# The rows of a small added product are kept twice, in two strips of partitions, and its two halves read one copy each

## The chip, the cores and the metric

The kernel runs on one core of a Trainium2 chip. The metric is the device time of one execution in microseconds (us); lower is better. The engines of a core run side by side and wait for one another by semaphores: TensorE (PE for its products, PEld for its weight loads), VectorE (DVE), ScalarE (ACT), GpSimd (POOL) and SyncE (SP), which here only issues transfers.

## The reference, cut to what matters

Two layers work on x of 4 x 512 tokens of 512 numbers. The first is a gated expert layer chosen by token id; the change does not touch it. The second is a feed-forward layer with quantised operands:

```
def bitlinear158(x, w, b):
    xq = act_quant(rms_norm(x))       # per token: whole numbers of -128..127 times a scale
    wq = weight_quant(w)              # -1, 0, 1 times one scale
    return jnp.einsum('bsd,od->bso', xq, wq) + b
h = jax.nn.silu(bitlinear158(x, w1, b1))      # w1: 2048 x 512, b1: 2048, "the first bias"
h = jax.nn.gelu(h, approximate=False)
h = layer_norm(h, ln_g, ln_b)
return bitlinear158(h, w2, b2)                # w2: 512 x 2048
```

and x + ffn(layernorm(x)) is returned. The kernel computes z = xq wq^T in whole numbers, adds b1 divided by the token's scale a1, and lets ScalarE multiply by a1 inside the SiLU: a1 * (z + b1 / a1). The products b1 * (1 / a1) are made by TensorE too, with b1 and 1 / a1 each cut into bf16 parts: six pairs of parts, hence a product with K = 6 rows.

## The kernel before, in words

The 2048 tokens are sorted by expert into 16 tiles of 128 tokens. Every engine has its own stream of instructions, written out by hand in the order in which it runs; nothing is scheduled by a tool.

The expert layer takes steps i = 0 to 20, and the rounding, cutting and transposing of w1 and w2 lies among these steps. The transposes of the weights are transfers on SP's queue (line 336), eight pieces for w1, then eight for w2. Between the two sets SP copies the first bias into `b1_rows`, six rows of 2048 numbers, with one transfer per row (line 345). TensorE waits for all of them before the first product of the second layer.

The inverse scales: DVE works out 1 / a1 of eight tiles at a time and cuts them into parts; TensorE transposes them into six rows (`inverse_rows`, line 1102); DVE copies these rows from PSUM to `inv_rows[h]` (`evacuate_inverses`, line 866), once for tiles 0 to 7 in step 17, once for tiles 8 to 15 after the last step, right ahead of the pair loop.

The second layer of one tile t:

- `first_half(t, h)`, h = 0, 1: TensorE fills two of the four PSUM banks of z, 8 products of 128 x 128 by 128 x 512 (line 1115), and then adds the bias to each bank with one K = 6 product (line 1119): weights `inv_rows`, 6 x 128, moving `b1_rows`, 6 x 512. This pair of K = 6 products is called **the bias pair** below; there are 32 of them, two per tile. It may start when ScalarE has emptied the same banks of the tile before.
- ScalarE: SiLU of each half (line 545), GELU (line 597), the sum of squares for the variance (line 603), later another sum of squares (line 610). SiLU and GELU need a table load between them.
- DVE: `centre` (lines 957 and 962), `scale_shift` (line 969), `largest` (line 973), small scales, `output` (line 993), and `evacuate_q2` (line 952), which empties the bank of a transpose.
- POOL: powers (lines 452, 458), quantising (line 462), stores (line 466).
- TensorE: `transpose_q2` (16 transposes, line 1182) and `second_product` (16 products, line 1189).

Tiles go in pairs A = 2n, B = 2n + 1 through a loop n = 0 to 7. TensorE has done the first halves of tiles 0 to 3 ahead of the loop ((t, h) means first half h of tile t); in pair n < 6 its order is: first_half(A+4, 0), transpose A, first_half(A+4, 1), transpose B, second product of A, both first halves of B+4, second product of B. DVE's order in a pair is centre A, centre B, evacuate_q2(B-2), scale_shift A, output A-2, scale_shift B, largest and scales of A, then of B, output B-2, evacuate_q2(A).

Of the kernel before, what the change touches and what calls it, by code (L numbers as in the profile page):

```python
# [19 lines left out]
BF16 = mybir.dt.bfloat16  # L20
# [5 lines left out]
P = 128  # L26
# [5 lines left out]
T = TOKENS // P  # L32
# [15 lines left out]
def build(nc, x, itok, ctx, w1, b1, ln_g, ln_b, w2, b2, out):  # L48
# [7 lines left out]
    with stack:  # L56
        def sb(name, shape, dt):
            return stack.enter_context(nc.sbuf_tensor(name, shape, dt))

        def sem(name):  # L60
            return stack.enter_context(nc.semaphore(name))
# [35 lines left out]
        h_buf = sb("h_buf", [P, 2 * D], F32)  # L97
        h32 = h_buf[:, 0:D]
        h_half = h_buf[:, D:2 * D].bitcast(F16).rearrange("p (h d) -> p h d", h=2)
        silu1 = sb("silu1", [P, D], F32)  # L100
# [1 line left out]
        g_half = sb("g_half", [P, 2, D], F16)  # L102
        gT = sb("gT", [P, 2 * D], F16)
        q_row = sb("q_row", [P, 2, D], F32)
        inv_first = sb("inv_first", [6, T // 2 * P], BF16)


        slot_w = g32[:, 0:3 * E * UNITS].rearrange("p (f e j) -> p f e j", f=3, e=E)
# [66 lines left out]
        b1_s = sb("b1_s", [T, 3, P], BF16)  # L175
# [19 lines left out]
        def wq(n):  # L195
            if n < 2:
                return wq_first[:, n, :]
            at = (n - 2) * PIECE // 2 if n < PIECES else n * PIECE // 2
            return w_raw[0][:, at:at + PIECE // 2].bitcast(F16)

        b1_rows = h_buf[:, :].bitcast(BF16)[0:6, :]
        inv_rows = [inv_first[:, :], silu1[:, :].bitcast(BF16)[0:6, :]]


        ctf = ct[:, :].bitcast(F32)
# [13 lines left out]
        def bank(n, k=1):  # L221
            return ps[:, n * 512:(n + k) * 512]
# [6 lines left out]
        ps_a = bank(7).bitcast(BF16)  # L229
# [30 lines left out]
        ln_g_in, ln_b_in, b1_rows_in = sem("ln_g_in"), sem("ln_b_in"), sem("b1_rows_in")  # L260
        res_ok = [sem(f"res_ok{m}") for m in range(4)]
        a1_step, a1_ok, tra, inv_rows_ok = (sem(n) for n in ("a1_step", "a1_ok", "tra", "inv_rows_ok"))
# [30 lines left out]
        def after(eng, s, v):  # L293
            if v > 0:
                eng.wait_ge(s, v)
# [22 lines left out]
        @block.sync  # L318
        def _(sp):
            sp.dma_start(tok_i[:, :], tok_v).then_inc(tok_in, 16)  # L320
            sp.dma_start(b1_f[:, :], b1.rearrange("(t p) -> t p", p=P)).then_inc(b1_in, 16)
            for e in range(E):
                sp.dma_start(ctx_raw.rearrange("p (e c k) -> p e c k", e=E, c=KD)[:, e],
                             ctx[e].rearrange("(c p) k -> p c k", p=P)).then_inc(ctx_in[e], 16)
            sp.wait_ge(x_head, 16 * (HEAD - 2))
            sp.dma_start(w_raw[1].rearrange("p (c f) -> p c f", f=F), w2_v).then_inc(w_in[1], 16)
            sp.wait_ge(chi_ok, E)
            sp.wait_ge(clo_ok, E)
            sp.dma_start(w_raw[0].rearrange("p (c d) -> p c d", d=D), w1_v).then_inc(w_in[0], 16)

            def weight_T(n):
                w, k = divmod(n, PIECES)
                sp.wait_ge(wq_ok, n + 1)
                if w == 1 and k == 6:
                    sp.wait_ge(wT_in[0][0], 16 * PIECES // 2)
                sp.dma_start_transpose(halves[:, n * PIECE:(n + 1) * PIECE].rearrange("p (n r) -> p n r", r=P),
                                       wq(n)).then_inc(wT_in[w][2 * k // PIECES], 16)

            for n in range(PIECES):
                weight_T(n)  # L340
            sp.wait_ge(b1_step, 5)
            sp.wait_ge(hlo_ok, T)
            sp.wait_ge(trh, T)
            for r, part in enumerate((0, 1, 2, 0, 1, 0)):
                sp.dma_start(b1_rows[r:r + 1, :].rearrange("a (t p) -> a t p", p=P),
                             b1_s[:, part, :].rearrange("t (a p) -> t a p", a=1)).then_inc(b1_rows_in, 16)
            for n in range(PIECES, 2 * PIECES - 2):
                weight_T(n)
            sp.wait_ge(mm1, UNITS)
            sp.dma_start(g_bc, ln_g.rearrange("(a d) -> a d", a=1).broadcast_to([P, F])).then_inc(ln_g_in, 16)  # L350
            weight_T(2 * PIECES - 2)
            sp.wait_ge(mm2, UNITS)
            sp.dma_start(b_bc, ln_b.rearrange("(a d) -> a d", a=1).broadcast_to([P, F])).then_inc(ln_b_in, 16)
            weight_T(2 * PIECES - 1)
            for p in range(2):
                sp.wait_ge(stored[p], 16 * PAIRS)
# [273 lines left out]
        def _(dve):  # L630
# [232 lines left out]

            def evacuate_inverses(h):
                dve.wait_ge(tra, h + 1)
                nc.vector.tensor_copy(inv_rows[h], ps_a[0:6, :]).then_inc(inv_rows_ok, 1)

            def evacuate_q(j):
                dve.wait_ge(trq, j + 1)
# [2 lines left out]
            def step(i):  # L872
# [28 lines left out]
                if i == FIRST_INV + 2:  # L901
                    evacuate_inverses(0)
# [93 lines left out]
            inverses(1)  # L996
            inverse_rests(1)
            evacuate_inverses(1)
            dve.wait_ge(ln_g_in, 16)
            for n in range(PAIRS):  # L1000
# [23 lines left out]
        def _(pe):  # L1024
# [6 lines left out]
            for c in range(T):  # L1031
                last = nc.tensor.matmul(ps_inv, one_row[:, c, :], one_tok[:, c, :], start=(c == 0), stop=(c == T - 1))
# [66 lines left out]
            def inverse_rows(h):  # L1099
                pe.wait_ge(a1_ok, h + 1)  # L1100
                for n in range(T // 2):
                    last = nc.tensor.transpose(ps_a[0:6, n * P:(n + 1) * P], a1s[:, h * T // 2 + n, :], ident_bf[:, :])
                last.then_inc(tra, 1)

            def first_half(t, h):
                if t == 0 and h == 0:
                    for part in range(2):
                        pe.wait_ge(wT_in[0][part], 16 * PIECES // 2)
                    pe.wait_ge(b1_rows_in, 6 * 16)
                pe.wait_ge(q1T_ok, t + 1)  # L1110
                after(pe, act_ok, 2 * (t - 1) + h + 1)
                pe.wait_ge(inv_rows_ok, 1 if t < T // 2 else 2)
                for n in (2 * h, 2 * h + 1):
                    for k in range(KD):
                        nc.tensor.matmul(bank(n), q1T[:, t * D + k * P:t * D + (k + 1) * P],  # L1115
                                         w1T[:, n * 4:(n + 1) * 4, k, :], start=(k == 0), stop=False)
                at = t % (T // 2) * P
                for n in (2 * h, 2 * h + 1):
                    last = nc.tensor.matmul(bank(n), inv_rows[2 * t // T][:, at:at + P],  # L1119
                                            b1_rows[:, n * 512:(n + 1) * 512], start=False, stop=True)  # L1120
                last.then_inc(z_ok, 1)

            def first_product(t):
                for h in range(2):
                    first_half(t, h)

            def step(i):
# [42 lines left out]
                if i == UNITS - 1:  # L1170
                    first_half(0, 0)
                if i == UNITS:
                    first_half(0, 1)
# [20 lines left out]
            first_half(1, 1)  # L1194
            first_product(2)
            inverse_rows(1)
            pe.wait_ge(inv_rows_ok, 2)
            first_product(3)
            for part in range(2):
                pe.wait_ge(wT_in[1][part], 16 * PIECES // 2)  # L1200
# [38 lines left out]
```

## Time and profile before

| | |
|---|---|
| three timed runs | 370.4, 370.74 and 374.17 us, median 370.74 us |
| the profiled execution | 374.25 us, of which the span from the first to the last instruction is 372.5 us |
| PE, DVE, ACT, POOL busy | 80%, 80%, 74%, 58% of the span |
| PE clock granted, mean | 0.953 of full speed |
| the 256 products of line 1115 | 64.9 us busy, 399 ns each |
| the 64 products of line 1119 | 20.0 us busy, 10.4 us on the first `inv_rows` and 9.6 us on the second |

Busy times are those of the records: products overlap in the engine, so that a record is longer than the distance from one start to the next. "Idle before" is the time for which an engine had nothing running, and the name behind the arrow is what ended it; "issue" is written where the profile names nothing. Times of rows are from the start of the span.

### The profile page before, as it was taken

To read this page: it belongs to the slowest core of one execution; us is meant where nothing else is said; L and a number is where in the kernel's file an instruction comes from. 1 tells how busy PE (TensorE), PEld (TensorE's weight loads), DVE (VectorE), ACT (ScalarE), POOL (GpSimd) and SP (SyncE) were. 2 spreads that over 40 slices of the span, in tenths; PEclk is the share of its full clock that TensorE was granted. 3 is DMA by queue.
4 is the path that set the end of the run, shared out by engine and by line. 5 is a ranking of instruction groups with operands and counts; after the bars stand their busy time and mean duration, and the time that the engine had idled before them with its cause. 6 is when DMAs were issued, how large, how long until landed. Compare 5 with 4: busy or idle time off the path is not lost.

```text
span 372.5 us, 6155 instructions
## 1 busy us (share of the span) xinstructions
PE 296.3 (80%) x1802; PEld 146.7 (39%) x1802; DVE 298.6 (80%) x507; ACT 275.7 (74%) x302; POOL 216.0 (58%) x262
## 2 busy tenths in 40 slices
PE   0338769999989989988964879989898989887283
PEld 0225445445545544444321333435253434333141
DVE  5769765479998898999738797798989898999921
ACT  3755864999886668566587997798989999895300
POOL 2461375546776898578407547456565747477622
PEclk9999989999999999999995987999999999999659
DMA  6916869100051089379970000000010000000001
GB/s 240 304 49 227 339 241 351 61 3 0 2 96 20 14 136 136 59 131 168 268 113 0 3 0 30 28 28 30 21 39 0 29 30 28 28 30 28 29 30 56
DMA packets 26959, 31.90 MB, mean 86 GB/s; under 512 B 17952, under 2 KB 17968, under 8 KB 26160
## 3 DMA queue, kind: packets, MB, share of 16 engines
q1 hardware_dynamic: 22256, 18.92, 18.4%
q0 software_dynamic: 4672, 12.59, 13.8%
q8 instruction: 17, 0.28, 0.3%
q14 instruction: 14, 0.11, 0.1%
HBM read 23.09 MB, written 4.19 MB: 73 GB/s over the span
## 4 chain that ended last, share of the span: by engine, by line
PE 54%; DVE 18%; issue 12%; POOL 8%; ACT 5%; DVEq 1%; POOLq 0%; ACTq 0%
PE ps L1081 16%; PE ps L1115 13%; PE ps L1189 12%; PE ps L1182 4%; PE ps L1119 4%; DVE stage L969 2%; PE ps L1045 2%; PE ps L1064 2%; POOL stage L443 2%; POOL h_buf L435 2%; DVE q_row L899 1%; DVE halves L763 1%; DVE pair_s L973 1%; POOL stage L462 1%; ACT gT L560 1%
## 5 line engine op out<-in xcount | busy, mean ns | idle before, releaser
L1115 PE MATMUL ps<-halves,q1T 128*128 128x512 f16 x256 | 64.9, 399 | 18.7 <-issue 10.7
L1189 PE MATMUL ps<-halves,stage 128*128 128x512 f16 x256 | 59.8, 389 | 1.2 <-DVE stage L952 1.2
L1081 PE MATMUL ps<-ct,hT 128*128 x228 | 56.7, 386 | 4.8 <-issue 2.9
L1081 PE MATMUL ps<-ct,gT 128*128 x228 | 53.0, 382 | 3.7 <-ACT gT L560 2.8
L466 POOL DMA_INDIRECT out_dram<-ct,gidx x16 | 27.9, 1746 | 37.1 <-DVE ct L993 36.0
L1115 PEld LDWEIGHTS ps<-halves,q1T 128*128 128x128 f16 x256 | 24.2, 101 | 53.3 <-issue 30.7
L545 ACT ACTIVATE stage<-ps,a 128x1024 f32<-128x1024 f32 x32 | 34.6, 1105 | 9.8 <-PE ps L1119 9.7
L969 DVE SCALAR_TENSOR_TENSOR stage<-stage,pair_s,ct 128x2048 f32<-128x2048 f32 x16 | 37.5, 2342 | 1.2 <-POOL pair_s L452 1.2
L962 DVE SCALAR_TENSOR_TENSOR stage<-stage,pair_s,hT 128x2048 f32<-128x2048 f32 x16 | 37.7, 2354 | 0.6
L1189 PEld LDWEIGHTS ps<-halves,stage 128*128 128x128 f16 x256 | 24.7, 100 | 32.5 <-issue 5.3
L603 ACT ACTIVATE ct<-stage,pair_s 128x2048 bf16<-128x2048 f32 x16 | 32.0, 2000 | 6.5 <-DVE pair_s L957 6.2
L973 DVE TENSOR_REDUCE pair_s<-stage 128x1 f32<-128x2048 f32 x16 | 36.4, 2276 | 0.0
L462 POOL TENSOR_SCALAR stage<-stage,pair_s 128x2048 f32<-128x2048 f32 x16 | 31.6, 1978 | 6.7 <-DVE pair_s L985 5.9
L610 ACT ACTIVATE ct<-stage 128x2048 bf16<-128x2048 f32 x16 | 30.5, 1909 | 5.9 <-DVE stage L969 5.9
L1081 PEld LDWEIGHTS ps<-ct,gT 128*128 128x128 f16 x228 | 22.2, 98 | 27.5 <-issue 6.5
L1081 PEld LDWEIGHTS ps<-ct,hT 128*128 x228 | 21.8, 99 | 28.5 <-issue 10.1
L560 ACT ACTIVATE gT<-ps 128x1024 f16<-128x1024 f16 x19 | 19.3, 1016 | 18.4 <-PE ps L1045 18.3
L597 ACT ACTIVATE stage<-stage 128x2048 f32<-128x2048 f32 x16 | 30.5, 1905 | 0.1
L1182 PE MATMUL ps<-ident,stage 128*128 128x128 f16 x256 | 18.7, 231 | 12.3 <-POOL stage L462 10.9
L952 DVE TENSOR_SCALAR stage<-ps 128x2048 f16<-128x2048 f16 x16 | 19.5, 1221 | 11.1 <-PE ps L1182 11.1
L431 POOL TENSOR_SCALAR q_row<-q_row,qmul 128x512 f32<-128x512 f32 x16 | 15.8, 986 | 16.2 <-DVE qmul L934 16.2
L385 POOL DMA_INDIRECT x_slots<-in_x_dram,gidx x16 | 16.5, 1032 | 13.8 <-DVE gidx L692 9.0
(174 smaller groups left out, 582.2 us busy)
## 6 DMA issues: line engine op xcount, KB each, us to landing
stage<-in_L_ffn_w_dram SPq DMA_DIRECT2D x2, 4096.0 KB, 14.4
stage<-in_ctx_dram SPq DMA_DIRECT2D x4, 1024.0 KB, 9.1
x_slots<-in_L_ffn_b_dram POOLq DMA_DIRECT2D x4, 1024.0 KB, 10.0
hT<-in_L_ffn_ln_g_dram SPq DMA_DIRECT2D x1, 1024.0 KB, 5.4
ct<-in_L_ffn_ln_b_dram SPq DMA_DIRECT2D x1, 1024.0 KB, 6.6
x_slots<-in_x_dram,gidx POOLq DMA_INDIRECT x16, 3.7
out_dram<-ct,gidx POOLq DMA_INDIRECT x16, 3.5
halves<-stage SPq DMA_TRANSPOSE x14, 4.2
```

The source lines that it names most:

```text
L462: nc.gpsimd.tensor_scalar(q2[p], nrm[p], qmul2[:, p:p + 1], MAGIC + HALF_BITS, ALU.mult, ALU.add).then_inc(q2_ok, 1)
L545: nc.scalar.activation(hid[p][:, part], ps_z[:, part], ACT.Silu, scale=a1[:, t:t + 1]).then_inc(act_ok, 1)
L597: nc.scalar.activation(hid[p], hid[p], ACT.Gelu, accum_out=hsum[:, p:p + 1]).then_inc(gelu_ok, 1)
L603: nc.scalar.activation(squares, hid[p], ACT.Square, bias=negmu[:, p:p + 1], accum_out=ssq[:, p:p + 1]).then_inc(ssq_ok, 1)
L610: nc.scalar.activation(squares, nrm[p], ACT.Square, accum_out=ssr[:, p:p + 1]).then_inc(ssr_ok, 1)
L962: nc.vector.scalar_tensor_tensor(nrm[p], hid[p], negmu[:, p:p + 1], g_bc, ALU.add, ALU.mult).then_inc(cen_ok, 1)
L969: nc.vector.scalar_tensor_tensor(nrm[p], nrm[p], rstd3[:, p:p + 1], b_bc, ALU.mult, ALU.add).then_inc(nrm_ok, 1)
L973: nc.vector.tensor_reduce(am2[:, p:p + 1], nrm[p], AX.X, ALU.max, apply_absolute_value=True).then_inc(am2_ok, 1)
L1081: last = nc.tensor.matmul(dst, lhsT(a * KD + k), ct[:, bass.ds(off + (b * KD + k) * D, D)], start=(n == 0 and k == 0), stop=(n == 2 and k ...
L1115: nc.tensor.matmul(bank(n), q1T[:, t * D + k * P:t * D + (k + 1) * P], w1T[:, n * 4:(n + 1) * 4, k, :], start=(k == 0), stop=False)
L1182: last = nc.tensor.transpose(ps_t2[:, k * P:(k + 1) * P], q2_half[p][:, k * P:(k + 1) * P], ident[:, :])
L1189: last = nc.tensor.matmul(ps_o[p], q2T[p][:, k * P:(k + 1) * P], w2T[:, k, :], start=(k == 0), stop=(k == KF - 1))
```

## The change

The six rows of the bias and of the inverses are stored twice, in partitions 0 to 5 and in partitions 32 to 37. SP therefore issues 12 row transfers instead of 6, at the same place of its queue; DVE makes two copies instead of one in each `evacuate_inverses`; the semaphores' counts are doubled. In a bias pair the product of the first bank reads partitions 0 to 5, and that of the second bank partitions 32 to 37. No engine's order changes otherwise, and the sizes of all products stay.

```
-        inv_first = sb("inv_first", [6, T // 2 * P], BF16)
+        inv_first = sb("inv_first", [38, T // 2 * P], BF16)
...
-        b1_rows = h_buf[:, :].bitcast(BF16)[0:6, :]
-        inv_rows = [inv_first[:, :], silu1[:, :].bitcast(BF16)[0:6, :]]
+        b1_rows = h_buf[:, :].bitcast(BF16)[0:38, :]
+        inv_rows = [inv_first[:, :], silu1[:, :].bitcast(BF16)[0:38, :]]
...
             for r, part in enumerate((0, 1, 2, 0, 1, 0)):
-                sp.dma_start(b1_rows[r:r + 1, :].rearrange("a (t p) -> a t p", p=P),
-                             b1_s[:, part, :].rearrange("t (a p) -> t a p", a=1)).then_inc(b1_rows_in, 16)
+                for at in (r, 32 + r):
+                    sp.dma_start(b1_rows[at:at + 1, :].rearrange("a (t p) -> a t p", p=P),
+                                 b1_s[:, part, :].rearrange("t (a p) -> t a p", a=1)).then_inc(b1_rows_in, 16)
...
             def evacuate_inverses(h):
                 dve.wait_ge(tra, h + 1)
-                nc.vector.tensor_copy(inv_rows[h], ps_a[0:6, :]).then_inc(inv_rows_ok, 1)
+                for at in (0, 32):
+                    nc.vector.tensor_copy(inv_rows[h][at:at + 6, :], ps_a[0:6, :]).then_inc(inv_rows_ok, 1)
...
-                    pe.wait_ge(b1_rows_in, 6 * 16)
+                    pe.wait_ge(b1_rows_in, 12 * 16)
...
-                pe.wait_ge(inv_rows_ok, 1 if t < T // 2 else 2)
+                pe.wait_ge(inv_rows_ok, 2 if t < T // 2 else 4)
...
                 for n in (2 * h, 2 * h + 1):
-                    last = nc.tensor.matmul(bank(n), inv_rows[2 * t // T][:, at:at + P],
-                                            b1_rows[:, n * 512:(n + 1) * 512], start=False, stop=True)
+                    row = n % 2 * 32
+                    last = nc.tensor.matmul(bank(n), inv_rows[2 * t // T][row:row + 6, at:at + P],
+                                            b1_rows[row:row + 6, n * 512:(n + 1) * 512], start=False, stop=True)
...
-            pe.wait_ge(inv_rows_ok, 2)
+            pe.wait_ge(inv_rows_ok, 4)
```

## Rows read from the trace of the kernel before

**Rows 1.** The page's chain that ended last, shares of the span by line.
```profile
PE ps L1081 16%; PE ps L1115 13%; PE ps L1189 12%; PE ps L1182 4%; PE ps L1119 4%; DVE stage L969 2%; PE ps L1045 2%; PE ps L1064 2%; POOL stage L443 2%; POOL h_buf L435 2%; DVE q_row L899 1%; DVE halves L763 1%; DVE pair_s L973 1%; POOL stage L462 1%; ACT gT L560 1%
```

**Rows 2.** Busy time by windows: two turns of the pair loop, evacuate_q2(A) to evacuate_q2(A).
```profile
core 0: us, PE busy (x) PEld busy (x) DVE busy (x) ACT busy (x) POOL busy (x), PEclk, DMA share, GB/s
...
255.63:275.67 20.04, 18.32 (x105) 8.10 (x104) 18.72 (x20) 18.71 (x19) 12.54 (x13) 1.00 0.08 28
315.75:334.73 18.98, 16.08 (x94) 7.09 (x92) 18.63 (x21) 17.64 (x19) 11.46 (x13) 1.00 0.08 28
```

**Rows 3.** Timeline (start, length, count, [idle before <- releaser]): DVE, evacuate_q2(A), n = 0 to 2.
```profile
211.93 1.22 DVE L952 TENSOR_SCALAR stage<-ps 128x2048 f16<-128x2048 f16 x1 [2.20 <-PE ps L1182]
...
235.59 1.22 DVE L952 TENSOR_SCALAR stage<-ps 128x2048 f16<-128x2048 f16 x1 [2.51 <-PE ps L1182]
...
255.63 1.22 DVE L952 TENSOR_SCALAR stage<-ps 128x2048 f16<-128x2048 f16 x1 [0.96 <-PE ps L1182]
```

**Rows 4.** Timeline, TensorE, the second half of pair n = 2.
```profile
264.03 1.89 PE L1115 MATMUL ps<-halves,q1T 128*128 128x512 f16 x8 [1.72 <-issue]
...
274.03 0.60 PE L1119 MATMUL ps<-h_buf,silu 6*128 6x512 bf16 x2
274.57 1.07 PE L1182 MATMUL ps<-ident,stage 128*128 128x128 f16 x16
```

**Rows 5.** Timeline, ScalarE, the same stretch.
```profile
262.81 2.12 ACT L545 ACTIVATE stage<-ps,a 128x1024 f32<-128x1024 f32 x2
...
276.99 2.00 ACT L603 ACTIVATE ct<-stage,pair_s 128x2048 bf16<-128x2048 f32 x1 [0.67 <-DVE pair_s L957]
```

**Rows 6.** Timeline in narrow windows: a bias pair and its neighbours, instruction by instruction.
```profile
253.47 0.59 PE L1115 MATMUL ps<-halves,q1T 128*128 128x512 f16 x2
253.68 0.38 PE L1115 MATMUL ps<-halves,q1T 128*128 128x512 f16 x1
253.99 0.39 PE L1119 MATMUL ps<-h_buf,silu 6*128 6x512 bf16 x1
...
254.00 0.09 PEld L1119 LDWEIGHTS ps<-h_buf,silu 6*128 6x128 bf16 x1
...
254.22 0.37 PE L1119 MATMUL ps<-h_buf,silu 6*128 6x512 bf16 x1
...
254.53 1.07 PE L1182 MATMUL ps<-ident,stage 128*128 128x128 f16 x16
```

**Rows 7.** Timeline, ahead of the pair loop: the waits around the copied inverses.
```profile
166.14 1.90 PE L1081 MATMUL ps<-ct,hT 128*128 x8 [1.00 <-DVE g L918]
...
184.37 0.40 PE L1096 MATMUL ps<-ident,q_row 128*128 128x128 f16 x4 [0.31 <-POOL q_row L431]
...
187.13 1.11 ACT L545 ACTIVATE stage<-ps,a 128x1024 f32<-128x1024 f32 x1 [1.85 <-PE ps L1119]
...
192.34 0.68 DVE L866 COPY silu<-ps 6x1024 bf16<-6x1024 bf16 x1 [5.48 <-PE ps L1102]
192.95 0.13 DVE L957 TENSOR_SCALAR pair_s<-pair_s 128x1 f32<-128x1 f32 x1
...
200.34 3.57 PE L1115 MATMUL ps<-halves,q1T 128*128 128x512 f16 x8 [8.04 <-ACT stage L545]
```

**Rows 8.** SP's issues and TensorE's first use (timeline); the page's landing time.
```profile
154.31 4.96 SPq L345 DMA_DIRECT2D h_buf<-b_s  x6
159.31 15.73 SPq L336 DMA_TRANSPOSE halves<-stage  x6
...
172.28 1.89 PE L1115 MATMUL ps<-halves,q1T 128*128 128x512 f16 x8
...
h_buf<-b_s SPq DMA_DIRECT2D x6, 4.0 KB, 2.0
```

**Rows 9.** Windows and timeline where the granted clock was halved in pair n = 0.
```profile
221.47:228.29 6.82, 6.82 (x17) 1.72 (x15) 6.68 (x8) 5.05 (x6) 3.50 (x5) 0.50 0.10 38
...
220.72 2.88 PE L1115 MATMUL ps<-halves,q1T 128*128 128x512 f16 x8 [2.12 <-issue]
```

## The prediction

> **What bounds the kernel now.** I read the chain of waits first. The products of TensorE make up most of what ended last, and the K = 6 products of line 1119 have 4% of the span to themselves [rows 1]. A share says nothing about whether shortening them shortens the chain, so I took the busy time by windows next. One turn of the pair loop takes 20.04 us, with PE, DVE and ACT all busy for 18.3 to 18.7 us of it, at full clock (1.00, which is 2.4 GHz) [rows 2]: no engine is full, so a loop of waits sets the period. The timeline shows where it closes. DVE stands idle 0.96 us in each turn until TensorE's transpose of A has ended [rows 3]; the transpose comes right behind a bias pair without a gap, and TensorE has worked through from 264.03 on, where it had idled 1.72 us [rows 4]. The profile names nothing for that idle time ("issue"), but by the kernel's order these products wait for the bank that ScalarE's SiLU of 262.81 empties [rows 5]. So the ring is: DVE evacuate_q2(A) and centre A, ACT's variance of B, table load and SiLU, then TensorE: three first halves, the second product of B, the transpose of A, and DVE again. Three bias pairs (265.85, 268.21, 274.03; one is shown in [rows 4]) lie on it.
>
> When TensorE is not late, the period is DVE's own. The turn from 315.75 to 334.73 has no first half behind it, and takes 18.98 us with DVE busy for 18.63 [rows 2]. That is the floor: 1.06 us under the usual turn.
>
> **What a bias pair costs, and what is saved.** Products of line 1115 start 0.21 to 0.22 us apart (253.47, 253.68). The first K = 6 product starts 0.31 us after the last of them, the second 0.23 us after the first, and the transposes 0.31 us after the second [rows 6]. So 0.09 us is lost on entering the pair and again on leaving it; the change leaves both. The 0.23 us between the two is what it aims at. The trace holds no two products at work in different strips of partitions, so the saving is bounded: nothing, if the second still waits for the first to stream, and 0.23 us if they start together. The nearest row to choose by is the second weight load: it starts 0.01 us after the first product [rows 6], so weights do not hold the second back. I take a start 0.02 us later, a saving of **0.21 us a pair**, at full clock; at half clock twice that.
>
> **The pair loop.** Four turns (n = 1 to 4, 20.04 us each) have three pairs on the ring: 0.63 us a turn. That fits under every slack I find: DVE's idle 0.96 us, the floor 1.06 us, and ACT's 0.67 us of waiting for DVE ahead of the variance of A [rows 2, 3, 5]. The last is nearly used up; with a larger saving ACT would be late next. 4 x 0.63 = 2.52 us. The turn n = 0 took 23.66 us (211.93 to 235.59 [rows 3]), as the granted clock was 0.50 (1.2 GHz) for 6.82 us after an idle stretch of 2.12 us [rows 9]. Its pairs would save 0.43 + 0.21 + 0.21 = 0.85 us, or 0.63 us in an execution where the clock stays. The turn n = 5 is DVE's, and n = 6 and 7 have no bias pair: nothing.
>
> **Ahead of the loop.** Each second copy of inverses delays DVE by the distance from copy to next instruction, 0.61 us (192.34 to 192.95 [rows 7]), both times on the path.
> - In step 17 the copy stands ahead of DVE's g, for which TensorE had idled 1.00 us at 166.14 [rows 7]: +0.61.
> - The bias pair of (0, 0) is on TensorE's path: -0.21. Those of (0, 1) and (1, 0) are not, since TensorE waits at 184.37 for POOL's row [rows 7]. So 184.37 moves by +0.40, and ACT's SiLU of 187.13, which waits for the pair of (1, 1), by +0.19.
> - The second copy waits for TensorE's transposes of the inverses, which come three pairs after 184.37: 0.40 - 0.63 = -0.23, plus the copy 0.61: +0.38 at DVE's centre. That is later than ACT's +0.19, so it passes through the variances and the SiLU to TensorE's 200.34 [rows 7].
> - The pair of (3, 0), partly at half clock, gives back 0.21 to 0.43. The loop starts **0.1 us late** (from -0.05 to +0.17). If the copies were hidden it would start 1.1 us early; if nothing were saved on the pairs, 1.2 us late.
>
> A rule speaks against the copies. The Trainium skill ("VectorE: DVE Perf Modes", section "Two Vector instructions with no wait between them") has an instruction whose output starts in another group of 32 partitions than the last one begin only when all before it have ended. By it a copy would cost its whole 0.68 us, and the instruction behind it 0.07 us more: some 0.3 us on the sum, still inside the forecast's range. No row here shows it, as every DVE output starts at partition 0.
>
> **SP and the transfers.** Six issues took 4.96 us; six more push the transposes of w2, which begin at 159.31, to about 164.3 [rows 8]. The last row then lands near 166.3, with 2.0 us to landing; TensorE asks at 172.28 [rows 8]: 6 us of cover, and any lateness beyond it would count one for one. The six transposes behind them take 15.73 us, mostly waiting for their pieces, and DVE first needs w2 after 192.95 [rows 7, 8]. I cost this at nothing.
>
> **Sum.** In the profiled execution: +0.1 - 0.85 - 2.52 = -3.3 us, 374.25 to 371.0. That execution (span 372.5, 1.75 us around it) stands 3.5 us above the median 370.74, about what its half-clock turn costs: 23.66 - 20.04 = 3.6 us. I read the median as a run without that fall, though nothing shows it. There the sum is +0.1 - 0.63 - 2.52 = -3.05: **367.7 us**.
>
> **The rivals.**
> 1. *One fall of the clock more than in the median run*, in turn n = 0, where the profiled one has it, or elsewhere. The idle stretch ahead of it grows by the pair that now ends sooner, 2.12 to 2.33 us, which speaks for it; two of three timed runs seem to have had none. 367.7 + 3.6 = 371.3 us. Chance 0.17.
> 2. *No overlap*: the second product streams behind the first as now. Then only the copies count: 370.74 + 1.2 = 371.9 us. The trace neither excludes nor shows it. Chance 0.07. The Trainium skill speaks against it ("TensorE: Matmul & The Clock Gate", section "The mechanism" of part 3): products in different row groups start about 4 ns apart. No row here shows that.
> 3. *Going from one strip to the other empties the array*, as entering and leaving the pair does [rows 6]: the second product starts 0.31 us after the first, 0.08 us later than now. 15 pairs in the loop lose 1.2 us, with the copies 2.4: 373.1 us. Chance 0.04. "TensorEngine Tiling (Array Packing)" of the Trainium skill, section "Key Properties", has the array drained by a change of mode, not of tile, which would exclude it; the 0.09 us in and out agree with its first half.
> 4. *Slower*: TensorE's own gain halves its clock in the loop. TensorE's wait for ScalarE, 1.72 us a turn [rows 4], grows to 1.93 us, as TensorE reaches it one pair sooner while ScalarE's side of the ring stays. After 1.72 us the clock held in four turns; after 2.12 us it fell [rows 9]; 1.93 lies between. Each fall costs 3.6 us, so two turns it is 374.9 us, and with all four 382.1: two falls make it slower than before. Against it: the new gap is still under the one that fell. Chance 0.06.
> 5. *The copies hide* in slack that I did not see: 367.7 - 1.1 = 366.6 us or a little less. Chance 0.05.
>
> **The numbers.** The forecast has 0.61. Its own range is 366.6 to 368.6: pairs between 0.15 and 0.23 us (15 x 0.15 = 2.25, 15 x 0.23 = 3.45), and the loop's start between 0.7 us early and late by 0.2 (with the rule on copies 0.4). The range of eight in ten runs from 366.4 to 372.0: it takes in rivals 1, 2 and 5 and leaves out 3, 4 and the edges, some 0.2. A per cent is 3.7 us, about what a measurement of this kernel can tell from no change, since its runs lie that far apart. The forecast is 0.8% faster; some four in ten of its cases, and rival 5, pass below 367.0: faster 0.30. Slower is rival 4: 0.06. Within 1%: 0.64.
>
> **What would show it.** Right: in a bias pair the second product starts within 0.03 us of the first; entering and leaving still take 0.31 us; turns n = 1 to 4 take 19.4 us, DVE's idle ahead of evacuate_q2(A) is 0.3 us, ACT's ahead of the variance of A almost nothing; TensorE's gap is 1.9 us at clock 1.00; two copies 0.6 us each ahead of the loop. Wrong: a second product 0.2 us or more behind the first; a turn at clock 0.50 among n = 1 to 4; TensorE waiting at its first bias pair for the rows; turns at 19.4 us with the loop starting over 0.5 us late.

## The result and the profile after

Measured side by side, the kernel before took 371.49 us (median of six runs, 369.56 to 374.17) and the changed one 366.98 us (six runs, 365.66 to 367.83): a ratio of 0.9858, with a 95% interval of 0.982 to 0.9895, so 1.4% faster. The ratio is the comparison's own estimate; the medians alone stand 4.5 us, or 1.2%, apart. In a second comparison the changed kernel took 366.42 us against 372.65, ratio 0.9849 (0.9806 to 0.9892). The forecast was 367.7 us, within the range of 366.4 to 372.0, but it put most of its chance on "within 1%", and the time came out clear of that.

The profiled execution took 365.66 us, span 363.9 us, mean clock 0.957; PE was busy for 286.1 us, DVE for 299.9. First the page's chain that ended last, shares of the span by line; TensorE's share by engine went from 54% to 39%, DVE's from 18% to 27%:

```profile
PE ps L1084 14%; PE ps L1118 9%; PE ps L1193 8%; DVE stage L972 5%; DVE pair_s L976 4%; PE ps L1186 3%; PE ps L1048 2%; POOL stage L464 2%; DVE q_row L902 2%; POOL stage L445 2%; POOL h_buf L437 2%; PE ps L1123 1%; DVE stage L955 1%; ACT ct L519 1%; DVE x_slots L888 1%
```

The K = 6 products (line 1119 before, 1123 now) fell from 4% to 1%, and DVE's `scale_shift` (972) and `largest` (976) rose from 2% and 1% to 5% and 4%. Most of that shift belongs to this one execution: four further traces of the changed kernel (e5, e12, e15, e16 below) have TensorE at 49 to 50%, DVE at 20 to 21%, these two lines at 2 to 3% and 1%, and line 1123 at 2%. Next a bias pair of the changed kernel in narrow windows (start, length, engine, line), against [rows 6]:

```profile
250.26 0.38 PE L1118 MATMUL ps<-halves,q1T 128*128 128x512 f16 x1
250.57 0.39 PE L1123 MATMUL ps<-h_buf,silu 6*128 6x512 bf16 x2
250.57 0.09 PEld L1123 LDWEIGHTS ps<-h_buf,silu 6*128 6x128 bf16 x2 [0.42 <-issue]
250.89 0.29 PE L1186 MATMUL ps<-ident,stage 128*128 128x128 f16 x2
```

Two products fit into the 0.39 us of one, and their weights are loaded together; by the unrounded times the second starts 4 ns behind the first, where it was 226 ns; in all 32 pairs it is 3 or 4 ns. The 0.31 us into the pair (250.26 to 250.57) stays, and the way out of it takes 0.01 us more (0.317 us for 0.307, unrounded). A pair saves 0.21 us net.

Windows of the changed kernel (PE, PEld, DVE, ACT, POOL busy; clock), turns n = 0, 2 and 5 against [rows 2, 3], and the stretch where its clock was halved against [rows 9]:

```profile
core 0: us, PE busy (x) PEld busy (x) DVE busy (x) ACT busy (x) POOL busy (x), PEclk, DMA share, GB/s
209.83:229.55 19.72, 19.07 (x105) 8.35 (x104) 18.66 (x20) 19.58 (x21) 11.01 (x12) 0.92 0.04 14
248.95:268.34 19.39, 17.46 (x105) 8.02 (x104) 18.72 (x20) 18.70 (x19) 12.51 (x13) 1.00 0.08 29
307.13:326.12 18.99, 15.45 (x94) 7.03 (x92) 18.64 (x20) 18.30 (x19) 12.11 (x13) 1.00 0.08 28
209.51:212.92 3.41, 3.41 (x12) 1.14 (x9) 3.06 (x3) 3.41 (x5) 1.04 (x1) 0.50 0.00 0
```

The usual turn is 0.65 us shorter (20.04 to 19.39), the floor of n = 5 unmoved. But turn 0 took 19.72 us where it had taken 23.66, and its half-clock stretch is 3.41 us instead of 6.82, and comes at the start of the turn, at 209.51. The timeline of DVE, the copies against [rows 7] and evacuate_q2(A), n = 0 to 2, against [rows 3]:

```profile
161.42 1.38 DVE L869 COPY inv_first<-ps 6x1024 bf16<-6x1024 bf16 x2
162.83 0.69 DVE L913 TENSOR_REDUCE am<-q_row 128x1 f32<-128x512 f32 x1
...
189.58 1.39 DVE L869 COPY silu<-ps 6x1024 bf16<-6x1024 bf16 x2 [4.83 <-PE ps L1105]
191.00 0.15 DVE L960 TENSOR_SCALAR pair_s<-pair_s 128x1 f32<-128x1 f32 x1
...
209.83 1.22 DVE L955 TENSOR_SCALAR stage<-ps 128x2048 f16<-128x2048 f16 x1 [2.04 <-PE ps L1186]
229.55 1.23 DVE L955 TENSOR_SCALAR stage<-ps 128x2048 f16<-128x2048 f16 x1 [0.71 <-PE ps L1186]
248.95 1.22 DVE L955 TENSOR_SCALAR stage<-ps 128x2048 f16<-128x2048 f16 x1 [0.32 <-PE ps L1186]
```

Two copies take 1.41 us to the next instruction (161.42 to 162.83; 189.58 to 191.00 is 1.42), 0.70 to 0.71 each. Where one copy held DVE for 0.61 us, the second adds 0.8. DVE's idle in a turn fell from 0.96 to 0.32 us. TensorE's timeline, and ScalarE's variance of A, against [rows 4, 5, 9]:

```profile
208.65 1.14 PE L1186 MATMUL ps<-ident,stage 128*128 128x128 f16 x16 [1.73 <-POOL stage L464]
209.59 3.54 PE L1118 MATMUL ps<-halves,q1T 128*128 128x512 f16 x8
...
218.55 1.89 PE L1118 MATMUL ps<-halves,q1T 128*128 128x512 f16 x8 [0.65 <-issue]
...
257.34 1.89 PE L1118 MATMUL ps<-halves,q1T 128*128 128x512 f16 x8 [1.93 <-issue]
...
269.66 2.00 ACT L605 ACTIVATE ct<-stage,pair_s 128x2048 bf16<-128x2048 f32 x1
```

TensorE's idle in the loop grew from 1.72 to 1.93 us and the clock held; ScalarE's 0.67 us of waiting is gone. Ahead of the loop TensorE waits 1.73 us for POOL, and the clock falls behind that wait. SP's issues and the first use of the rows by TensorE, against [rows 8]:

```profile
151.77 9.14 SPq L347 DMA_DIRECT2D h_buf<-b_s  x12
160.96 12.23 SPq L337 DMA_TRANSPOSE halves<-stage  x6
...
170.04 1.89 PE L1118 MATMUL ps<-halves,q1T 128*128 128x512 f16 x8
```

The twelve issues end at 160.9 us, 9 us ahead of the products at 170.04, which wait for nothing.

### The profile page after: what moved, and what is told of

The parts are those of the page before. It is cut to its first block, busy times and chain, and to the rows that moved or that the text cites. A ratio compares the mean times of both kernels' runs of the same rounds, so it can differ in the third digit from the quotient of the medians.

```text
span 363.9 us, 6163 instructions
## 1 busy us (share of the span) xinstructions
PE 286.1 (79%) x1802; PEld 144.7 (40%) x1802; DVE 299.9 (82%) x509; ACT 275.9 (76%) x302; POOL 215.7 (59%) x262
## 4 chain that ended last, share of the span: by engine, by line
PE 39%; DVE 27%; issue 15%; POOL 9%; ACT 6%; DVEq 1%; POOLq 0%; ACTq 0%
PE ps L1084 14%; PE ps L1118 9%; PE ps L1193 8%; DVE stage L972 5%; DVE pair_s L976 4%; PE ps L1186 3%; PE ps L1048 2%; POOL stage L464 2%; DVE q_row L902 2%; POOL stage L445 2%; POOL h_buf L437 2%; PE ps L1123 1%; DVE stage L955 1%; ACT ct L519 1%; DVE x_slots L888 1%
## 5 line engine op out<-in xcount | busy, mean ns | idle before, releaser
L1118 PE MATMUL ps<-halves,q1T 128*128 128x512 f16 x256 | 64.0, 395 | 19.2 <-issue 10.3
```

## The experiments

**Is it the overlap, and what do the copies cost?** e1 keeps copies and transfers but runs both products on the first strip; e2 gets both strips of inverses from one copy.

```
e1:  - row = n % 2 * 32
     + row = 0
e2:  a1s: 64 columns a tile, the six parts in columns 0-5 and again in 32-37 (same DVE operations, wider output)
     - nc.tensor.transpose(ps_a[0:6, ...], a1s[:, h * T // 2 + n, :], ident_bf)
     + nc.tensor.transpose(ps_a[0:38, ...], a1s[:, n, 0:38], ident_bf)
     - for at in (0, 32): nc.vector.tensor_copy(inv_rows[h][at:at + 6, :], ps_a[0:6, :])
     + nc.vector.tensor_copy(inv_rows[h], ps_a[0:38, :])
     ... (a1s moves into the buffer of ident_f and ones_f; POOL clears it once, and DVE waits for that)
```

> The changed kernel, but both products of a bias pair read partitions 0 to 5; the second copies and the 12 row transfers stay. Theory (the overlap in TensorE is the gain, the copies are a cost): the second product starts 0.23 us after the first again, turns n = 1 to 4 of the pair loop take 20.0 us again, and the loop starts 0.8 to 1.4 us later than before the change; time 0.8 to 1.4 us over the kernel before, so about 372.5 us, slower than the changed kernel by 5 to 6 us. Rival (the gain has another source, such as where buffers lie or when the clock falls): within 1.5 us of the changed kernel, 366 to 368.5 us.

> The changed kernel, with both strips written by one copy: the parts of the inverses stand twice in the transposed operand (columns 0 to 5 and 32 to 37), so that the transpose fills both strips of PSUM and DVE copies 38 partitions at once. Theory (each second copy lies on the path, 0.7 us from its start to the next start): one copy of 0.6 to 0.7 us in each place, the loop starts 0.8 to 1.4 us earlier than in the changed kernel, 365.6 to 366.2 us against 367.0. Rival (the second copies are hidden by other waits): within 0.3 us of the changed kernel.

e1 took 372.65 us against 372.82, ratio 0.9983 (0.9948 to 1.0017): without the overlap the gain is gone, which leaves the copies and transfers nothing to gain by. Its turns are 20.03 to 20.04 us again, and its turn 0 has the clock's fall (22.08 us). Timeline of e1, a bias pair on TensorE:

```profile
253.52 0.60 PE L1123 MATMUL ps<-h_buf,silu 6*128 6x512 bf16 x2
```

The second product streams behind the first. The price of the copies without savings (1.2 us by the prediction, 0.8 to 1.4 expected here) did not show in the time, whose interval reaches only to +0.6: this part missed. In e1's trace the loop starts 48.75 us after the first copy of inverses, 0.7 us later than in the kernel before (48.09, mean of the five traces below). e2 took 366.24 us, ratio 0.9828 (0.9793 to 0.9862), a little over the 365.6 to 366.2 expected and not told from the changed kernel by the time. Its timeline on DVE:

```profile
191.09 0.68 DVE L871 COPY silu<-ps 38x1024 bf16<-38x1024 bf16 x1 [4.78 <-PE ps L1107]
191.70 0.14 DVE L962 TENSOR_SCALAR pair_s<-pair_s 128x1 f32<-128x1 f32 x1
```

A copy of 38 partitions has the 0.61 us of one of six; the loop of e2 starts 47.33 us after its first copy, that of the changed kernel 48.40 (mean of five traces, 47.92 to 48.67): as far as one trace of e2 tells, the second copies cost 1.1 us there.

**Where did the extra 2 us come from?** The forecast took the clock's fall in turn 0 for an accident of the profiled execution. More traces of both kernels as they are (e5, also timed; seven single executions):

> The changed kernel once more, on one chip with the next three and with the kernel before. Theory (besides 3 us of shorter bias pairs, the change loses less in turn n = 0, where the kernel before often has a half-clock stretch on its path): 4.5 to 6 us under the kernel before, 366.5 to 367.5; in its trace turn n = 0 takes under 20.5 us and turns n = 1 to 4 take 19.4 us. Rival (the clock's falls are dealt out the same to both, and the first comparison was luck of the draw): 3 to 4 us under the kernel before, and as many runs over 369 us as the kernel before has over 373.

> The kernel before, one more trace. Theory (its turn n = 0 often holds a half-clock stretch behind the idle stretch of 2.1 us): turn n = 0 takes 22 to 24 us. Rival (the stretch in the first trace was an exception): 20.0 us. Either way turns n = 1 to 4 take 20.0 us, and the first part, up to 60 us, may differ by 2.5 us from the first trace.

> The kernel before, one more trace for the count of half-clock stretches in turn n = 0, which two of two traces of it have had. Theory (they are the rule there): 22 to 24 us. Rival (a matter of chance in each execution, the same for both kernels): 20.1 us in about every second trace.

> The changed kernel, one more trace for the same count. Theory (its turn n = 0 has no half-clock stretch on the path): 19.7 to 19.9 us, as in its two traces so far. Rival (chance, the same for both kernels): 21.5 to 23.5 us in about every second trace.

> The kernel before, another trace for the count. Theory (the half-clock stretch is the rule in turn n = 0 of this kernel): 22 to 24 us. Rival (chance, as often in both kernels): 20.1 us in about every second trace.

> As the trace before it: by the theory turn n = 0 takes 22 to 24 us, by the rival 20.1 us in about every second trace.

> The changed kernel, another trace for the count. Theory (the stretch is rarer here, or comes where it is hidden): 19.7 to 19.8 us. Rival (chance, as often in both kernels): 21.4 us in about every second trace.

> As the trace before it: by the theory turn n = 0 takes 19.7 to 19.8 us, by the rival 21.4 us in about every second trace.

e5's 366.42 us lie at the edge of the 366.5 to 367.5 expected, and none of its runs is over 369 us, where the rival would have had some. Read from the ten traces (us; "start" is evacuate_q2(A, 0) after the first copy of inverses; "fall" the start of the half-clock stretch, and its length; the idle stretches are TensorE's):

```
trace    first copy  start  turn 0  turn 1  idle before loop  idle in turn 0  fall near loop
before   163.97     +47.97  23.66   20.04   1.40              2.12            221.5, 6.8 (turn 0)
e6       161.12     +48.63  22.54   20.04   0.40              2.58            219.3, 3.4 (turn 0)
e11      164.25     +48.00  23.01   20.04   -                 3.05            222.1, 3.4 (turn 0)
e13      164.07     +48.10  23.67   20.03   1.40              2.12            221.8, 6.8 (turn 0)
e14      163.71     +47.75  22.08   20.04   1.40              2.12            220.8, 3.4 (turn 0)
after    161.42     +48.41  19.72   19.39   1.73              0.65            209.5, 3.4 (ahead)
e5       163.19     +48.67  19.79   19.40   1.40              2.32            none
e12      163.34     +47.92  21.44   19.40   1.82              2.33            220.2, 3.4 (turn 0)
e15      161.57     +48.45  19.56   19.40   1.82              0.65            209.4, 3.4 (ahead)
e16      163.69     +48.57  19.40   19.40   1.83              0.95            210.7, 3.4 (ahead)
```

Before, every trace has the fall in turn 0, as expected of e6, e11, e13 and e14. In the changed kernel it is there in one of five; in three it comes some 10 us sooner, behind the wait for POOL. The one is e12, which missed its expectation (19.7 to 19.9 us); e15 and e16 came out below theirs. e13's timeline on TensorE and one row of ScalarE, and its windows:

```profile
211.07 1.07 PE L1182 MATMUL ps<-ident,stage 128*128 128x128 f16 x16 [1.40 <-POOL stage L462]
...
220.97 2.83 PE L1115 MATMUL ps<-halves,q1T 128*128 128x512 f16 x8 [2.12 <-issue]
...
224.88 1.11 ACT L545 ACTIVATE stage<-ps,a 128x1024 f32<-128x1024 f32 x1 [1.12 <-PE ps L1119]
...
204.70:221.80 17.10, 13.58 (x83) 6.12 (x83) 14.50 (x18) 16.60 (x17) 7.88 (x8) 1.00 0.01 1
221.80:228.60 6.80, 6.80 (x16) 1.72 (x15) 6.66 (x8) 4.97 (x6) 3.61 (x5) 0.50 0.10 39
```

and the same of e15:

```profile
208.68 1.30 PE L1186 MATMUL ps<-ident,stage 128*128 128x128 f16 x16 [1.82 <-POOL stage L464]
209.78 3.38 PE L1118 MATMUL ps<-halves,q1T 128*128 128x512 f16 x8
...
218.57 1.89 PE L1118 MATMUL ps<-halves,q1T 128*128 128x512 f16 x8 [0.65 <-issue]
...
209.40:212.80 3.40, 3.40 (x15) 1.41 (x12) 2.75 (x3) 3.40 (x5) 1.18 (x1) 0.50 0.00 0
```

In e13 the clock (0.50, 1.2 GHz) falls 0.8 us into products that ScalarE waits for, 1.12 us at 224.88, and turn 0 pays. In e15 it falls on products that have slack behind them: they run longer, and TensorE's later idle is 0.65 us instead of 2.12. The same halving is then free: e15's start (+48.45) and turn 0 (19.56) are no longer than those of e5, which has no fall (+48.67, 19.79). The length of the idle stretch alone does not decide it, as e12 and e5 show; a row of each, TensorE in turn 0:

```profile
220.07 3.43 PE L1118 MATMUL ps<-halves,q1T 128*128 128x512 f16 x8 [2.33 <-issue]
```

```profile
220.65 1.89 PE L1118 MATMUL ps<-halves,q1T 128*128 128x512 f16 x8 [2.32 <-issue]
```

After 2.33 us the clock fell; after 2.32 us it held, and so it did in e2 after 2.45 us. What makes the difference was not found.

**How much is that, with the fall taken away?** e3 and e4 give TensorE idle products in both stretches, e3 in the kernel before, e4 in the changed one; they write a bank that the next product starts afresh.

```
+ def fill(count, at):
+     for _ in range(count):
+         nc.tensor.matmul(bank(at), ident[:, :], w1T[:, 0:4, 0, :], start=True, stop=True)
  ...
  first_product(3)
+ fill(6, 7)
  ...
  second_product(A, 0)
+ if n == 0: fill(8, 7)
```

> The kernel before, with 6 idle products of 128 x 512 after the first product of tile 3 and 8 after the second product of A in turn n = 0, written to a PSUM bank that is free there; they add no result. Theory (the runs of the kernel before differ because the granted clock falls in or ahead of turn n = 0 in many of them): the clock stays at 1.00 from about 204 us on to the tail, turn n = 0 takes about 20.0 us, and the median is 369.5 to 370.5, 1 to 2 us under the kernel before, with the runs closer together. Rival (the spread comes from elsewhere, or the products cost as much as they save): median within 0.5 us of the kernel before, runs as far apart.

> The changed kernel with the same idle products. Theory (the changed kernel suffers less of these falls than the kernel before, which is why it gained more than 3 us): the median stays within 0.7 us of the changed kernel, 366.3 to 367.5, and the distance to the filled kernel before is 2.7 to 3.3 us, the four turns of 0.64 us, the pairs of turn 0 and the late start. Rival (the change itself is worth 4.5 us without the clock): the distance of the two filled kernels is 4 us or more.

e3 took 370.92 us (369.5 to 370.5 expected), ratio 0.9945 (0.9915 to 0.9975), e4 367.22 us, 0.9841 (0.981 to 0.9871). Windows of e3 over the loop:

```profile
208.20:334.40 126.20, 114.81 (x658) 50.89 (x658) 115.16 (x128) 118.35 (x115) 78.56 (x75) 1.00 0.06 24
```

No fall is left; turn 0 is 20.08 us in e3 and 19.80 in e4, only 0.28 apart. Filling helps the kernel before by 1.9 us and the changed one not at all, as the theory wants. The distance between the two is 3.7 us, above the 2.7 to 3.3 expected and short of the rival's 4. Part of that may be the experiment's own doing, as far as one trace of each tells. In e3's trace TensorE was late from the half-clock stretch ahead of the loop (transposes at 212.45 without any idle ahead), so the six idle products, 1.3 us, lay on its path, while e4 still idled 0.53 us there; e3 starts its loop 49.49 us after the first copy, e4 47.89. The half-clock stretch there took 13.65 us in e3 and 6.83 in e4.

**Loop and head apart.** e9 has the two strips only in the loop, e10 only ahead of it (tiles 0 to 3).

```
e9:   - row = n % 2 * 32
      + row = n % 2 * 32 if t >= 4 else 0
e10:  + row = n % 2 * 32 if t < 4 else 0
```

> The changed kernel, with the two strips used for tiles 4 to 15 alone (the first halves inside the pair loop); tiles 0 to 3 read one strip for both products. Theory (the gain lies in the loop: four turns of 0.64 us, and a turn n = 0 that is 2 to 4 us shorter since its bias pairs and its place against the clock's falls change): within 0.8 us of the changed kernel, 366.4 to 367.8 us, turns n = 1 to 4 of 19.4 us. Rival (the pairs ahead of the loop pay for the copies): 1 us or more over the changed kernel, the loop starting 0.8 us later.

> The changed kernel, with the two strips used for tiles 0 to 3 alone (the first halves ahead of the pair loop). Theory: turns n = 1 to 4 take 20.0 us, turn n = 0 is again 22 to 24 us where the clock falls in it, 371.5 to 372.7 us, no better than the kernel before. Rival (the fall in turn n = 0 goes away because of what is done ahead of the loop): turn n = 0 at 20.1 us, 369 to 370 us.

Both missed. e9 took 369.77 us, ratio 0.9892 (0.9844 to 0.994): two of its six runs (366.66, 367.33) lie in the theory's interval, the other four at 369.65 to 371.02. e10 took 370.27 us, 0.9923 (0.9888 to 0.9957), 1.2 us below its interval. What e9's rival had did come, over 1 us more than the changed kernel and a loop that starts later (49.33 us after the first copy, for 48.40), but most of e9's loss is in turn 0. e9's profiled execution is of the upper group. Its timeline, DVE's evacuate_q2(A) for n = 0 to 2:

```profile
212.58 1.23 DVE L955 TENSOR_SCALAR stage<-ps 128x2048 f16<-128x2048 f16 x1 [2.43 <-PE ps L1186]
...
235.19 1.23 DVE L955 TENSOR_SCALAR stage<-ps 128x2048 f16<-128x2048 f16 x1 [2.30 <-PE ps L1186]
...
254.59 1.23 DVE L955 TENSOR_SCALAR stage<-ps 128x2048 f16<-128x2048 f16 x1 [0.32 <-PE ps L1186]
```

Its loop turns are 19.40 us as forecast, but turn 0 is 22.61 us: its clock fell there (at 222.5), as in the kernel before, behind 3.48 us of idle. In this execution TensorE, with long pairs and a long half-clock stretch ahead of the loop (to 208.8), had no wait for POOL behind which the fall could have come early. The pairs ahead of the loop, costed at about nothing, seem to matter for where the clock falls. Over all traces without idle products, the fall in turn 0 is there in seven of seven with long pairs ahead of the loop (the kernel before, e1, e9) and in two of seven with short ones (the changed kernel, e2, e10). By the ratios against the kernel before: neither (e1) -0.6 us, head alone -2.9, loop alone -4.0, both -5.6 (e5's 0.9849). e10's one trace is of its longest execution (373.94 us, the other eleven 367.20 to 371.52): with short pairs ahead of the loop and a wait for POOL of 1.61 us the clock still fell in turn 0 (at 223.3; 22.08 us), and the later turns took 20.04 us, as the theory had it. No trace shows an execution of e10 near its median, and the parts of its -2.9 us stay open.

**Keeping the clock.** e7 is e2 with 32 idle products ahead of first_product(3) and 8 in turn 0; e8 adds 24 behind second_product(B, 1) of the last pair but one.

```
e7:  + fill(32, 7)                        # ahead of first_product(3)
     + if n == 0: fill(8, 7)              # behind second_product(A, 0)
e8:  + if n == PAIRS - 2:                 # behind second_product(B, 1)
     +     pe.wait_ge(act_ok, 2 * T)
     +     fill(24, 0)
```

> The kernel with one copy for both strips, and with idle products (no result, to a free bank) in the two idle stretches of TensorE that end with line 1115 at 200 us and in turn n = 0: 32 and 8 of them. Theory (the first product of tile 3 is on the path and runs at half clock since TensorE idled 8 us ahead of it): the clock stays at 1.00 from 190 us to the tail, the first half of tile 3 takes 1.9 us instead of 3.5, the loop starts 1.5 to 1.9 us earlier, 364.3 to 364.8 us. Rival (the half clock there is hidden by ScalarE's own work): 366.0 to 366.5, as with one copy alone.

> The last kernel, with 24 more idle products behind the second product of tile 13, where TensorE waits 6.7 us for POOL before the last pair. Theory (the last pair's transposes and second products are on the path and run at half clock): they run at 1.00, 2.5 to 3 us less in the tail, 361.5 to 362 us. Rival (the path there is DVE's and the clock costs little): within 0.5 us of the last kernel.

e7 took 364.36 us, ratio 0.9794 (0.9754 to 0.9833), e8 361.74 us, 0.9718 (0.9677 to 0.9758), the fastest of all: 10.9 us under the kernel before on the same chip. Both times are as expected. Timeline of e8 on TensorE, and a window of its last 30 us:

```profile
190.07 7.08 PE L1135 MATMUL ps<-halves,ident 128*128 128x512 f16 x32 [0.78 <-DVE silu L871]
197.56 1.89 PE L1120 MATMUL ps<-halves,q1T 128*128 128x512 f16 x8 [0.41 <-issue]
...
341.40 1.07 PE L1192 MATMUL ps<-ident,stage 128*128 128x128 f16 x16 [1.33 <-POOL stage L466]
345.26 7.07 PE L1199 MATMUL ps<-halves,stage 128*128 128x512 f16 x32
...
328.70:355.90 27.20, 20.40 (x117) 9.82 (x115) 17.71 (x20) 4.92 (x6) 13.35 (x14) 1.00 0.12 46
```

and the last pair in e5, which has no idle products:

```profile
345.91 1.89 PE L1186 MATMUL ps<-ident,stage 128*128 128x128 f16 x16 [6.71 <-POOL stage L464]
350.86 7.75 PE L1193 MATMUL ps<-halves,stage 128*128 128x512 f16 x32
```

Without idle products TensorE idles 8 to 9 us for ScalarE ahead of tile 3, and behind the idle products that half of tile 3 takes 1.89 us instead of 3.57 [rows 7]; at the end 6.71 us of idle go, and the transposes take 1.07 us instead of 1.89.

## Why the prediction was right and wrong

In the order of its steps, with means over the five traces of each kernel.

- **The saving of a pair** held: the second product was forecast 0.02 us behind the first and came 0.004 us behind it, and leaving the pair costs 0.01 us more than before, so 0.21 us is saved, as forecast. Rivals 2 (no overlap) and 3 (strips empty the array) fell with the same rows. "TensorE: Matmul & The Clock Gate" of the Trainium skill, section "The mechanism" of part 3, has about 4 ns between products in different row groups: the trace agrees.
- **Turns 1 to 4** held: 4 x 0.64 = 2.56 us for 2.52; DVE's idle 0.32, TensorE's gap 1.93, ScalarE's wait used up, each as forecast. Rival 4 fell: in the five traces of the changed kernel no turn from 1 to 5 has a fall, and those behind lie in the tail.
- **The copies** were sized too low: a second copy adds 0.8 us, for 0.61, and the loop starts 0.3 us late (48.09 to 48.40 after the first copy), for 0.1. With 0.8 at both places the prediction's own sum gives 0.5; the five starts of a kernel lie 0.75 to 0.9 us apart, so the measured 0.3 is rough. The rule of "VectorE: DVE Perf Modes" of the Trainium skill, section "Two Vector instructions with no wait between them", by which an output in another group of 32 partitions holds the instruction until all before it have ended, was weighed and left out; the trace agrees with it (two copies 0.70 us apart, and 0.71 to the next, each start behind the end of a copy of 0.67 to 0.68). Rival 5 (copies hide, and the loop starts 1.1 us early) fell: it starts no earlier, and e2's trace, with one copy, starts 1.1 us sooner.
- **Turn 0 is the step that failed.** Its term was 0.63 to 0.85 us; the traces give 22.99 to 19.98, 3.0 us. The prediction read the median run as one without the fall, "though nothing shows it". All five traces of the kernel before have it. What lets some of its runs end low is something else: the trace that ends earliest (368.1 us, e6) reaches its first copy at 161.12 us, the others at 163.7 to 164.3, a part that the change does not touch, and e14 (369.4 us) has a shorter fall (3.4 us, turn 0 22.08) and a tail 1.0 us shorter than that of the first trace. So the fall belonged into the base, and the question to cost was whether the change keeps it there.
- **Rival 1** had the right place and the wrong sign. It looked at the idle stretch in turn 0 only, and judged by its length. The change also shortens TensorE's work ahead of the loop, and TensorE waits for POOL 1.73 to 1.83 us in four of five traces, instead of 1.40 or less; in three of them the clock falls there, where the half-clock products have slack.

The sum in means of traces: -3.0 (turn 0), -2.6 (turns 1 to 4), +0.3 (start), nothing in the tail (17.55 and 17.58 us): -5.3 us, against -5.3 to -5.6 by the two ratios (-4.5 and -6.2 by medians). The spans of the traces differ by 6.0 us; the rest lies ahead of the first copy (163.4 and 162.6 us in the mean), where two of the changed kernel's traces and one of the other's came early. That the time fell into the range is luck in part: the median it was taken from (370.74, three runs) was some 2 us low, about as much as the gain was underrated. Medians of 11 to 22 later runs of the kernel before are 372.65 to 373.43. (The upper end of the prediction's own range adds up to 368.7, not 368.6.)

That turn 0 gains through the clock is shown by the traces and by e3 and e4. That the shorter work ahead of the loop moves the fall is borne out by the table and by e9, but e12 and e10's trace, with short pairs and waits for POOL of 1.82 and 1.61 us, have the fall in turn 0 all the same; it is not shown by itself, and why the clock fell after 2.12 and 2.33 us in some executions and held after 2.32 and 2.45 in others stays open.

## What to carry to other kernels

Two products that use 6 rows of the array each cost here little more than one, in different strips of partitions and writing different banks. What they need twice is better made by one wider copy: a second copy to another strip cost DVE 0.8 us in the traces, though the times do not tell the two kernels apart. Before a stretch at half clock is called an accident of one profile, take a second one: if it is in each, its price is part of the base, and a change that moves work around it can gain or lose more there than by what it saves. Where an idle stretch is known, idle products into a free bank are a cheap trial: with them e8 came from e2's 366.24 us to 361.74 (by the ratios 0.9828 to 0.9718), nearly as much as the change itself gave; where TensorE is late already, as in e3, they cost their own length.

## What the runs showed of the hardware

- A fall of the granted clock costs by what runs in it: 3.4 us at half clock behind 1.73 to 1.83 us of idle was free ahead of the loop, next to e5 without a fall, and 3.4 to 6.8 us in turn 0 cost the kernel before 2.0 to 3.6 us (turns of 22.08 to 23.67 us for 20.08 in e3) and the changed one 1.6 (21.44 in e12 for 19.80 in e4).
- In the changed kernel the clock held in turns 1 to 5 after 1.93 us of idle, and fell elsewhere after 1.73; the length of the stretch before does not tell it.
- A copy of 38 partitions takes what one of six does: 0.68 us, 0.61 to the next instruction.
- The six transposes on SP took 12.23 us where they had taken 15.73 [rows 8]; they began 0.5 us ahead of the first copy of inverses instead of 4.7: a good part of the 15.73 was waiting. Single issues of this kind took 1.23 to 3.8 us.
- Two K = 6 products in different strips start 3 to 4 ns apart in all 32 pairs; going from 128-row products into such a pair still takes 0.31 us, where products of one kind follow at 0.22.
